# Product keys in one kernel: a dense product over all rows of each head's table, in place of gathered rows

## The edit

The stage is rewritten. Work is cut into 16 units of 512 tokens and two heads. For each unit and head, the 4096 rows of the head's table are taken in 32 chunks of 128 rows, so there are 1024 slots. In a slot TensorE makes, from the transposed similarities and a constant 0/1 matrix, the logits of 128 rows by 512 tokens (`ps_l`, fp32) and from one-hot rank data their ranks (`ps_m`, bf16); ScalarE takes the exponential; VectorE keeps it where the rank compare holds, else writes zero; and TensorE multiplies the table chunk, which arrives in plain transfers of eight chunks, by this sparse weight (`ps_kv`, fp32, 512 columns). `look(u+1)` is handed out step by step inside the slots of unit u by the three engines. It finds the 16 best as before, takes no positions of the candidates and builds one-hot tensors in bf16 (`hot`, 128 x 2048 an operation, 16 operations a unit), which 16 accumulating matmuls for each token tile and head turn and sum. Attention runs after all eight units of a batch, head by head, with scores transposed (keys on partitions), only causal pieces, and the negated maximum as a 65th contraction row; no probabilities are transposed. The scores are made a second time in the other layout for the maximum. The Python loops are unrolled. The inversion of a small matrix that the stage carries moves into the slots.

```diff
...
+NEG_SCORE = -1e30
+
+UNITS = 16
+UNITS_B = UNITS // B
+CHUNKS = 32
+SLOTS_U = 2 * CHUNKS
+PIECE = 8
+RING = 4
+GROUP = 512
+RANK_BASE = 100.0
+
...
+def attention_pieces():
+
+    out = []
+    for half in range(2):
+        last = 4 * half + 3
+        for kt in range(last + 1):
+            lo = max(512 * half, kt * P)
+            out.append((half, kt, lo, 512 * half + 512, kt == last))
+    return out
...
+        @block.sync
+        def _(sp):
+            for piece in range(UNITS * 2 * CHUNKS // PIECE):
+                u, q = piece // 8, piece % 8
+                hd = 2 * (u % 4) + q // 4
+                if piece >= RING:
+                    sp.wait_ge(kv_made, (piece - RING + 1) * PIECE)
+                sp.dma_start(table[:, piece % RING, :, :], d["pk_table"][hd, q % 4]).then_inc(landed[piece % RING], 16)
...
+            def look(u):
+                n, hp = u // 4, u % 4
+                base = u * X_USES
+                pe.wait_ge(x_kept, base)
+                pe.matmul(ps_x[:, :], w_pk[:, hp, :], xT[0:D, n * GROUP:n * GROUP + GROUP],
+                          start=True, stop=True).then_inc(x_made, 1)
+                yield
...
+                        t = 2 * half + j
+                        mm = pe.matmul(ps_x[:, j * 256:j * 256 + 256], qp[:, t * P:t * P + P], keys[:, hp, :],
+                                       start=True, stop=True)
+                    mm.then_inc(x_made, 1)
+                    yield
+                for hh in range(2):
+                    pe.wait_ge(x_kept, base + 3 + hh)
+                    pe.wait_ge(s2_ready, u + 1)
+                    for t in range(4):
+                        mm = pe.transpose(ps_x[:, t * P:t * P + P],
+                                          sim[:, t, hh, :, :].rearrange("p a k -> p (a k)"), ident[:, :])
+                    mm.then_inc(x_made, 1)
+                    yield
+                for t in range(4):
+                    for hh in range(2):
+                        pe.wait_ge(x_kept, base + 5 + t)
+                        pe.wait_ge(hot_ready, (u * 4 + t) * 2 + hh + 1)
+                        for i in range(TOPK):
+                            mm = pe.matmul(ps_x[:, hh * P:hh * P + P],
+                                           hot[:, t % 2, hh, :, :, i].rearrange("p a k -> p (a k)"), ident_bf[:, :],
+                                           start=(i == 0), stop=(i == TOPK - 1))
+                        if hh == 1:
+                            mm.then_inc(x_made, 1)
+                        yield
+
+            def turn_values(seg):
+                pe.wait_ge(kv_kept, seg + 1)
+                for t in range(4):
+                    mm = pe.transpose(ps_kv[:, seg % 2, t * D:t * D + D], vT[D:P, seg % 2, t * P:t * P + P],
+                                      ident[D:P, D:P])
+                mm.then_inc(vt_made, 1)
+
+            def gather(n):
+                seg, c = n // CHUNKS, n % CHUNKS
+                pe.wait_ge(w_done, n + 1)
+                if c == 0:
+                    pe.wait_ge(v_kept, seg - 1) if seg >= 2 else None
+                if n % PIECE == 0:
+                    piece = n // PIECE
+                    pe.wait_ge(landed[piece % RING], 16 * (piece // RING + 1))
+                pe.matmul(ps_kv[:, seg % 2, :], table[:, n // PIECE % RING, n % PIECE, :], w_now[:, n % 3, :],
+                          start=(c == 0), stop=(c == CHUNKS - 1)).then_inc(kv_made, 1)
+
...
+            def unit(u):
+                ahead = look(u + 1) if u + 1 < UNITS else iter(())
+                pe.wait_ge(x_kept, (u + 1) * X_USES)
+                for k in range(SLOTS_U):
+                    n = u * SLOTS_U + k
+                    hh, c = k // CHUNKS, k % CHUNKS
+                    if n >= 2:
+                        pe.wait_ge(exp_done, n - 1)
+                    pe.matmul(ps_l[:, n % 2, :], pick[:, c, :], simT[:, u % 2, hh, :],
+                              start=True, stop=True).then_inc(l_made, 1)
+                    if n >= 2:
+                        pe.wait_ge(w_done, n - 1)
+                    pe.matmul(ps_m[:, n % 2, :], pick_sign[:, c, :], rankT[:, u % 2, hh, :],
+                              start=True, stop=True).then_inc(m_made, 1)
+                    if k >= 2:
+                        gather(n - 2)
+                    elif u % UNITS_B:
+                        gather(n - 2)
+                    if k % CHUNKS == 8 and (u % UNITS_B or k >= CHUNKS):
+                        turn_values(n // CHUNKS - 1)
+                    invert(n)
+                    if k in PE_LOOK:
+                        next(ahead, None)
+
...
+            def queries(e):
...
+                    pe.wait_ge(qx_kept, 4 * e + 1 + j // 4)
+                    if e > 0 or j > 0:
+                        pe.wait_ge(max_done, TB * e + j)
+                    q = qT[0:D, r, j * P:j * P + P]
+                    diag = (j % 4) * P
+                    if j >= 4:
+                        pe.matmul(ps_m[:, 0, :], q, kT[0:D, hd, 0:512], start=True, stop=True)
+                    pe.matmul(ps_m[:, j // 4, 0:diag + P], q, kT[0:D, hd, j // 4 * 512:j * P + P], start=True, stop=False)
+                    pe.matmul(ps_m[:, j // 4, diag:diag + P], ident_bf[:, :], later_bf[:, 0, :],
+                              start=False, stop=True).then_inc(s_made, 1)
+                    yield
+                for half in range(2):
...
+            def scores(e, k):
+                half, kt, lo, hi, last = PIECES_B[k]
+                hd, r, n = e % PK_HEADS, e % 2, NP * e + k
+                diag = lo == kt * P
+                if k == 0:
+                    pe.wait_ge(qx_kept, 4 * e + 4)
+                if n >= 2:
+                    pe.wait_ge(p_done, n - 1)
+                mm = pe.matmul(ps_l[:, n % 2, 0:hi - lo], kT[:, hd, kt * P:kt * P + P], qT[:, r, lo:hi],
+                               start=True, stop=not diag)
+                if diag:
+                    mm = pe.matmul(ps_l[:, n % 2, 0:P], ident_bf[:, :], later_bf[:, 1, :], start=False, stop=True)
+                mm.then_inc(st_made, 1)
+
+            def values(e, k):
+                half, kt, lo, hi, last = PIECES_B[k]
+                hd, n = e % PK_HEADS, NP * e + k
+                pe.wait_ge(p_done, n + 1)
+                if kt == 0 and e > 0:
+                    pe.wait_ge(o_kept, 2 * (e - 1) + half + 1)
+                p = (e_now if n % 4 < 2 else w_now)[:, n % 2, 0:hi - lo]
+                mm = pe.matmul(ps_kv[0:D + 1, half, lo - 512 * half:hi - 512 * half], v_all[:, kt, hd, :], p,
+                               start=(kt == 0), stop=last)
+                if last:
+                    mm.then_inc(o_made, 1)
...
+            def attend(b):
+                first, last = b * PK_HEADS, (b + 1) * PK_HEADS
+                for _ in queries(first):
+                    pass
+                for e in range(first, last):
+                    ahead = queries(e + 1) if e + 1 < last else iter(())
+                    for k in range(NP):
+                        scores(e, k)
+                        next(ahead, None)
+                        if k > 0:
+                            values(e, k - 1)
+                        if k == 3 and e > first:
+                            project(e - 1, 1)
+                        if k == 8:
+                            project(e, 0)
+                    values(e, NP - 1)
+                    for _ in ahead:
+                        pass
+                project(last - 1, 1)
+
             pe.wait_ge(loaded, LOADS)
-            similarities(0)
-            similarities(1)
-            pe.wait_ge(cleared, 2)
+            pe.wait_ge(cleared, N_CLEARED)
...
+            for b in range(B):
+                for u in range(b * UNITS_B, (b + 1) * UNITS_B):
+                    unit(u)
+                end = (b + 1) * UNITS_B * SLOTS_U
+                gather(end - 2)
+                gather(end - 1)
+                turn_values(end // CHUNKS - 1)
+                pe.wait_ge(v_kept, end // CHUNKS)
+                attend(b)
 
         @block.scalar
...
-                            n = hd * TOPK + k
-                            g.indirect_dma_start(got[slot][:, k, :], None, d["pk_table"],
-                                                 bass.IndirectOffsetOnAxis(ap=rows[:, r, n:n + 1].bitcast(U32), axis=0)
-                                                 ).then_inc(landed[slot], 16)
...
+            def unit(u):
+                ahead = look(u + 1) if u + 1 < UNITS else iter(())
+                for k in range(SLOTS_U):
+                    n = u * SLOTS_U + k
+                    a.wait_ge(l_made, n + 1)
+                    if n >= 3:
+                        a.wait_ge(w_done, n - 2)
+                    a.activation(e_now[:, n % 3, :], ps_l[:, n % 2, :], ACT.Exp).then_inc(exp_done, 1)
+                    if u % UNITS_B or k >= CHUNKS:
...
+                    if k in ACT_LOOK:
+                        next(ahead, None)
...
+            def look(u):
```

(274 more changed lines are left out.)

480 lines of the change are left out of this document (204 added, 276 removed).

## What the kernel has to compute

```python
q = (x @ Wq).reshape(b, n, 8, 64) * 64 ** (-0.5)
# product keys: 8 heads, 2 x 64 keys of width 32
p = (x @ Wq_pk).reshape(b, n, 2, 8, 32).transpose(2, 0, 1, 3, 4)
sim = jnp.einsum('pbnhd,pkhd->pbnhk', p, pk_keys)
scores, idx = jax.lax.top_k(sim, 16)
index = (idx[0][..., :, None] + idx[1][..., None, :] * 64).reshape(b, n, 8, 256)
score = (scores[0][..., :, None] + scores[1][..., None, :]).reshape(b, n, 8, 256)
final, pk_idx = jax.lax.top_k(score, 16)
kv_scores = jax.nn.softmax(final, axis=-1)
ind = jnp.take_along_axis(index, pk_idx, axis=-1) + head * 4096
k = jnp.einsum('bnhk,bnhkd->bnhd', kv_scores, keys_table[ind])
v = jnp.einsum('bnhk,bnhkd->bnhd', kv_scores, values_table[ind])
# causal attention of the 8 heads, then the output weights
attn = softmax(where(causal, einsum('bihd,bjhd->bhij', q, k), -max))
out = einsum('bhij,bjhd->bihd', attn, v).reshape(b, n, 512) @ Wo
```

## The kernel as it stood

| | |
|---|---|
| median of 3 runs | 5837.61 us (5835.47 to 5848.49) |
| span of the profiled execution | 5831.8 us |
| product-key stage, from its norm to the next stage's norm | 1107.5 to 4189.8 us of the span |
| PE busy | 3370.5 us, 58% |
| DVE busy | 3741.7 us, 64% |
| ACT busy | 1404.2 us, 24% |
| POOL busy | 3250.0 us, 56% |
| DVE, mask and maximum of 128x512 fp32 from PSUM (L2622) | 685 ns for one |
| DVE, product of 128x1024 bf16 (L1845, another stage) | 692 ns for one |

### Its profile

One profiled execution on the slowest core, in us unless ns is written; L12 is line 12 of the kernel. 1 busy time (PEld: TensorE's weight loads), 2 busy tenths in 40 slices (PEclk: granted clock), 3 DMA queues, 4 the chain that ended last, 5 costly groups with the idle time before them and its releaser, 6 DMA issues. The chain is left out here.

```text
span 5831.8 us, 50584 instructions
## 1 busy us (share of the span) xinstructions
PE 3370.5 (58%) x13675; PEld 2414.5 (41%) x13709; DVE 3741.7 (64%) x8530; ACT 1404.2 (24%) x2517; POOL 3250.0 (56%) x2553
## 2 busy tenths in 40 slices
PE   4455777502454535545355453555799388888876
PEld 2123332301233323333233332433479277677664
DVE  6967888656456655566555665563363687878645
ACT  4646555100111111111111110111200044444421
POOL 1532888277777777777777777777000043433300
PEclk7766888655555555555555555555555555565555
DMA  0002000011111111111111111111000000000000
GB/s 18 0 1 59 1 1 0 19 43 45 49 46 44 45 46 50 44 46 46 46 50 44 45 46 46 49 45 50 6 15 0 11 1 0 0 0 0 0 9 8
DMA packets 82151, 156.50 MB, mean 27 GB/s; under 512 B 44868, under 2 KB 46599, under 8 KB 80457
## 3 DMA queue, kind: packets, MB, share of 16 engines
q0 software_dynamic: 65536, 134.35, 9.0%
q1 hardware_dynamic: 16456, 20.55, 1.4%
HBM read 154.24 MB, written 0.52 MB: 27 GB/s over the span
## 5 line engine op out<-in xcount | busy, mean ns | idle before, releaser
L2538 POOL DMA_INDIRECT pkm_got<-in_pk_table,pkm_rows x2048 | 2239.0, 1093 | 605.1 <-issue 603.0
L2389 PE MATMUL pkm_ps_sc<-pkm_kT,pkm_q_now 64*128 64x512 f32 x512 | 466.1, 1061 | 1162.8 <-DVE pkm_bias L2629 1150.9
L2017 POOL TENSOR_TENSOR gat_e<-gat_e,gat_cnt 128x2048 f32<-128x2048 f32 x64 | 351.5, 5492 | 1119.4 <-DVE gat_e L2041 1119.4
L2609 DVE TENSOR_TENSOR pkm_got<-pkm_got,pkm_weight 128x2048 f32<-128x2048 f32 x128 | 295.2, 2306 | 783.7 <-DMA pkm_got<-in_pk_table,pkm_rows 780.1
L2389 PEld LDWEIGHTS pkm_ps_sc<-pkm_kT,pkm_q_now 64*128 64x128 f32 x512 | 143.6, 309 | 1327.5 <-DVE pkm_bias L2629 1179.5
L1964 PE MATMUL gat_ps_a<-graph_feat,gat_turned 128*128 128x5 f32 x2048 | 430.9, 339 | 133.3 <-ACT gat_turned L2001 133.3
L1964 PEld LDWEIGHTS gat_ps_a<-graph_feat,gat_turned 128*128 128x128 f32 x2048 | 431.5, 315 | 161.3 <-ACT gat_turned L2001 160.5
L2414 PE MATMUL pkm_ps_o<-pkm_v_all,pkm_pT 128*128 128x65 f32 x2048 | 470.3, 421 | 0.0
L2414 PEld LDWEIGHTS pkm_ps_o<-pkm_v_all,pkm_pT 128*128 128x128 f32 x2048 | 446.7, 331 | 29.6 <-ACT pkm_pT L2488 25.0
L2484 ACT ACTIVATE pkm_probs<-pkm_masked,pkm_bias 128x1024 f32<-128x1024 f32 x128 | 146.9, 1148 | 1295.4 <-DVE pkm_bias L2629 1295.4
L1083 PE MATMUL treeo_ps<-tree_w,treeo_x_now 128*128 128x512 bf16 x1504 | 370.0, 406 | 127.9 <-DVE treeo_handed L1146 112.6
(11 more groups left out here) (617 smaller groups left out, 6610.8 us busy)
## 6 DMA issues: line engine op xcount, KB each, us to landing
pkm_got<-in_pk_table,pkm_rows POOLq DMA_INDIRECT x2048, 2.5
gate_raw<-in_tree_w SPq DMA_DIRECT2D x16, 512.0 KB, 8.2
conv_ids<-in_ids SPq DMA_DIRECT2D x2, 512.0 KB, 5.9
emb_pos<-in_positions SPq DMA_DIRECT2D x1, 1024.0 KB
keys_src<-in_edges SPq DMA_DIRECT2D x1, 1024.0 KB
keys_dst<-in_edges SPq DMA_DIRECT2D x1, 1024.0 KB
gat_loops<-in_loops SPq DMA_DIRECT2D x1, 992.0 KB
pkm_later<-in_pk_later SPq DMA_DIRECT2D x1, 960.0 KB
```

Source lines behind the costliest of these rows:

```text
L2017: g.tensor_tensor(e1[:, hd, :], e2[:, hd % 2, :], cnt[:, r, :], ALU.mult).then_inc(weighted, 1)
L2389: mm = pe.matmul(ps_sc[j][:, :], q_now[rows, hd // 2, :], kT[rows, hd // 2, j * 512:j * 512 + 512], start=True, stop=True)
L2538: g.indirect_dma_start(got[slot][:, k, :], None, d["pk_table"], bass.IndirectOffsetOnAxis(ap=rows[:, r, n:n + 1].bitcast(U32), axis=0)).th ...
L2609: v.tensor_tensor(rowsg[:, :, :], rowsg[:, :, :], bc(weight[:, r, hd, :].unsqueeze(2), [P, TOPK, 2 * D]), ALU.mult).then_inc(scaled, 1)
```

## Forecast, written ahead of the run

It took row fetches to bound the old stage, then TensorE and VectorE with the clock deciding: 1600 us for units, 100 first look, 400 attention, together 2100 to 2200 instead of 3082, so 4930 us for the kernel, range 4700 to 5350.

## On the chip

Run time went up by 1.9%.

The kernel became slower: 5952.5 us median of 4 runs (5934.65 to 5966.63) against 5837.59 us, ratio 1.0189 with a 95% interval of 1.0174 to 1.0203, so it is slower by about 2%. The range of the prediction, 4700 to 5350 us, was missed by 600 us.

A forecast was written before the change was run, and what follows sets the result against it.

The forecast's parts named there:

- the price of one 512-column fp32 matmul: In the slots and attention: 0.91 us at the 0.51 clock, thus about 0.45 us at full clock.
- 0.22 us for a bf16 matmul: In each slot: a bf16 matmul of 512 columns takes half the fp32 one's assumed 0.45 us at full clock.
- A slot: TensorE's work in each of 1024 slots: 1.1 us at full clock, 2.2 us at half.
- the slots with the one-hot matmuls between them: The stage's sixteen units, late slots not fully overlapped: 100 us a unit, 1600 us in all.
- The clock in the slots: The new matmul stream resembles the tree stage, clocked at 0.85, rather than this stage's old narrow matmuls at 0.51.
- The way to the other side: Clock stays at 0.50 with TensorE fully busy: 160 us a unit, attention 450, kernel about 5950 us; slower given 0.06.
- Attention: Per head and batch, 13 us at full clock or 27 at half, with handshakes 20 to 28; 400 us for sixteen.
- full-depth: The tree stage's 512-column matmuls, clocked at 0.85 at 73% busy, taken as the model for the new stream.
- VectorE: In the slots: about 0.7 us a slot for the masked product and 42 us a unit for the look, 87 a unit.
- The unhidden first look: Before the first slots, with nothing to hide it: costs 100 us.
- The row fetches: 2048 indirect DMAs, occupying GpSimd for 2239 us plus 605 us of issue, all go.

## Looking back

### Why the prediction was wrong

**The main cause: an fp32 matmul was counted at half its price.** The new stage is one nearly unbroken stream of TensorE work, and that stream is longer than the stage bound by row fetches that it replaces: 3213 us against 3082, and 5952.5 us against 5837.59 for the kernel. The prediction divided a group's busy time by its count (466.1 us by 512 at the 0.51 clock) and called the 0.91 us the price of one 512-column fp32 matmul. The count is of records, and an fp32 matmul has two: 16 tiles, 8 heads and 2 halves make 256 such matmuls in the program, not 512. The true prices are 1.82 us at half clock and 0.86 at full. The prediction's 0.22 us for a bf16 matmul came out right by luck, as half of a halved price. The work is done in 1024 slots, each of which takes 128 rows of a head's table against 512 tokens with two fp32 matmuls and one of bf16. A slot takes 2 x 0.86 + 0.21 = 1.93 us, where the prediction had 1.1, and the slots with the one-hot matmuls between them take 2237 us, where it had 1600. The Trainium skill says in "FP8 and Floating Point Precision", TensorE Precision Notes, that true fp32 takes four passes through the array. The trace agrees: 0.86 us is four times the 0.21 to 0.22 of the bf16 matmul of the same shape.

**That TensorE's stream, and nothing else, sets the slots, is shown.** With the logits made from bf16 operands alone, which gives up their precision, the slot fell to 1.29 us, the slots from 2237 to 1579 us, and the kernel to 5309.4 us, 9% below the kernel before the change on the same chip. With VectorE spared 126 us in the slots instead, the slots stayed at 2239 us. With both, they took 1578 us, as with the first alone.

**The clock in the slots was forecast well.** The prediction took the stream of 128-row, 512-column matmuls to be granted a high clock. It was granted 1.00 in the slots. The way to the other side that it named was a clock that stays at 0.50 and a time of about 5950 us. The time was met, but by luck: the slots had the full clock, only the attention had a low one, and that way's own terms (16 units at 160 us, 450 for attention, 100 for the first look, 2755 for the rest of the tower) add up to 5865 us, not 5950.

**Attention was sized at 400 us and took 900.** That is 56 us a head and batch, where it had 20 to 28. The same halved price is in it: 27 matmuls' worth of 512 fp32 columns cost 23 us at full clock and 46 at half. The prediction had 13 and 27; its own price gives 12 and 25. The larger part is the clock, which was 0.61 to 0.63 here and not full, though TensorE was busy 94 to 95% of the time. With zeros added so that the score matmuls use all 128 rows of the array, at the same columns and records, the clock was 0.96, the attention took 563.5 us (35 a head: the 23, and by difference 12 of smaller matmuls and waits) and the kernel 5641.6 us, 3.6% below the kernel before. So the clock in the attention was held down by score matmuls of 64 and 65 rows, and that cost 336 us, more than the 115 us by which the change lost. No run separates the effect of the 64-row matmuls from that of the 65-row ones. The prediction named "full-depth" as a mark of the clocked-up stage before and did not ask which rows the new attention uses. The Trainium skill, in "TensorE: Matmul & The Clock Gate", section Part 1, puts the clock down to how busy TensorE has been. Here the trace differs: busy time was about 95% of these stretches in the one case and 91% in the other, and the clock was lower where it was busier.

**VectorE was sized right and did not matter.** Forecast 87 us a unit; measured 682.81 us for the first 8 units, 85 each, the one-hot operations at 1.22 us as expected. The unhidden first look was put at 100 us and took 76, norm included. The row fetches went away whole, as forecast.

**The price alone explains the missed range, but not the loss.** With the right price the prediction's sum is 16 units of 140 us (124 of slots, 16 of one-hot matmuls), thus 2240, 76 for the first look, and sixteen heads at 23 us (full clock) to 46 (half), 370 to 740. That is 2690 to 3060 us for the stage against 3082, and 5440 to 5810 us for the kernel: above the forecast range, and still a gain of 7% down to nothing. The change became a loss through the 56 us a head that were measured, and the step that had those wrong, beside the price, was the clock of the attention. The 1113 us by which the stage exceeded 2100 are 637 in the slots and 500 in the attention, less 24 in the first look.

### What to carry to other kernels

Before a group's mean or its busy time per count is used as the price of a call, divide the count by the calls in the source; for every fp32 matmul counted here it came out at 2, and the call costs two records. When data movement is traded for dense TensorE work, compute that stream first, in bf16 columns with fp32 as four, and ask whether an operand can be bf16: here one of three matmuls was worth 650 us, in a run that gave up the precision of the logits, and no run shows one that keeps it. For matmuls of 64 or 65 rows look at the granted clock, and try rows of zeros up to 128: here they were worth 336 us with the same results.

### What the runs showed of the hardware

- In otherwise equal streams the granted clock depended on how many rows of the array the score matmuls use, and not on the busy share. At 64 and 65 rows it was 0.61 to 0.63 with TensorE busy 94 to 95% of the time; the same stream with 128 rows, zeros in the added ones, was granted 0.96 with 91%.
- 128 rows are not enough by themselves. In a later stage of the kernel before, TensorE had almost nothing but fp16 matmuls of 128 rows, with 32 columns of weights and 64 columns moving. It was busy the whole time and was granted 0.50 (the row has the columns of the windows view: length, busy time of PE, PEld, DVE, ACT and POOL, clock, DMA share, GB/s):

```profile
4300.00:4450.00 150.00, 150.00 (x1208) 149.83 (x1208) 62.88 (x460) 0.60 (x1) 0.00 (x0) 0.50 0.00 0
```

- The added rows of zeros cost no time in the matmul: the shortest record of a 512-column score matmul was 589 ns with 64 rows and 592 with 128. Filling them cost some 10 us before the first slot.
- A dense TensorE stream at the full clock hid VectorE work of four fifths of its own length: at 1.29 us a slot the slots took 1579 us with 1274 us of VectorE work under them, and 1578 with 1162.
